# A fused scan, attention and expert kernel: one convolution tap and one gate moved, and the last image routed in two halves

## The edit

In the scan, the first of the three taps of VectorE that stood in place 4 moves to place 3, and in place 4 the last gate of the ending image moves from before the taps to after `chunk_in`, which multiplies the decay. In attention, the last image is routed as two units of four tiles, `U1` and `U2`. Statistics, normalising and the rest take the range of tiles of a unit, the first unit's statistics stand at step 15 of the last pair, and both units have steps of their own from there on. The scatters of the image before the last signal two semaphores, one for each half of the tiles, so that the first unit can write its rows when the first half is out. In the experts, the first group's weights are asked for ahead of the second group's rows.

```diff
-TAPS_AT = {0: ((0, range(0, 3)),), 1: ((0, range(3, 6)),), 2: ((0, range(6, 9)),), 3: ((1, range(0, 1)),),
-           4: ((1, range(1, 4)),), 5: ((1, range(4, 6)),), 6: ((1, range(6, 9)),)}
+TAPS_AT = {0: ((0, range(0, 3)),), 1: ((0, range(3, 6)),), 2: ((0, range(6, 9)),), 3: ((1, range(0, 2)),),
+           4: ((1, range(2, 4)),), 5: ((1, range(4, 6)),), 6: ((1, range(6, 9)),)}
...
-                        if has(n - 1) and j == 4:
-                            gate_z(n - 1, 3)
...
                         if 0 <= step < G:
                             chunk_in(step)
+                        if has(n - 1) and j == 4:
+                            gate_z(n - 1, 3)
...
+            ROUTED = [(b, 0, NC) for b in range(B - 1)] + [(B - 1, 0, NH1), (B - 1, NH1, NC)]
+            NU = len(ROUTED)
+            U1, U2 = NU - 2, NU - 1
...
-            T0, T1 = -NP, (NG_ + PAIRS + 1) * NP
+            T0, T1 = -NP, (NG_ + 1) * NP
+            LASTG = NG_ - 1
...
+                if (g, p) == (NG_, 0):
+                    yield "rows", B - 1, 0
+                if (g, p) == (NG_, 2):
+                    yield "route", U1
+                if (g, p) == (NG_, 7):
+                    yield "rank", U1
+                if (g, p) == (NG_, 9):
+                    yield "rows", B - 1, 1
+                if (g, p) == (NG_, 10):
+                    yield "route", U2
+                if (g, p) == (NG_, 12):
+                    yield "rank", U2
...
+                        if (g, p) == (LASTG, 16):
+                            deviations(U1)
+                        if (g, p) == (NG_, 14):
+                            deviations(U2)
+                        if (g, p) == (NG_, 15):
+                            for n in range(KINDS * NH1):
+                                scatter(U1, n)
+                        if (g, p) == (NG_, 16):
+                            for n in range(KINDS * NH1):
+                                scatter(U2, n)
...
+                        if (g, p) == (NG_, 0):
+                            copy_rows(B - 1, 0)
+                        if (g, p) == (NG_, 1):
+                            second_copy(U1)
+                        if (g, p) == (NG_, 2):
+                            exponents(U1)
+                        if (g, p) == (NG_, 9):
+                            copy_rows(B - 1, 1)
+                            second_copy(U2)
+                        if (g, p) == (NG_, 10):
+                            exponents(U2)
...
+                    def last_routing(g, p):
+                        if (g, p) == (LASTG, 15):
+                            statistics(B - 1, 0)
+                            aggregates(U1)
+                        if (g, p) == (LASTG, 18):
+                            normalise(U1, range(0, NH1))
+                        if (g, p) == (NG_, 1):
+                            peaks_off(U1)
+                        if (g, p) == (NG_, 2):
+                            choose(U1)
+                        if (g, p) == (NG_, 7):
+                            statistics(B - 1, 1)
+                            aggregates(U2)
+                        if (g, p) == (NG_, 8):
+                            place_rows(U1)
+                        if (g, p) == (NG_, 9):
+                            normalise(U2, range(NH1, NC))
+                        if (g, p) == (NG_, 10):
+                            peaks_off(U2)
+                        if (g, p) == (NG_, 11):
+                            choose(U2)
+                        if (g, p) == (NG_, 12):
+                            place_rows(U2)
...
                     rows_of(0)
+                    weights_of(0)
                     rows_of(1)
-                    weights_of(0)
```

More of the change, by code:

```diff
@@ L1095, in hybrid_kernel @@
                 peak_off expo_ready gate_step router_in routerT_ready routerT_copied consts2_made counts_cast below_made pads_clear
[L1096 removed]
+                both_ready before_ready rank_ready rank_drained rows_ready slots_ready scattered scattered_late
                 wn_in wT_made wT_high wT_split wT_out counts_ready table_ready""".split()}
@@ L1278, in low, with deviations @@
                                          ).then_inc(a["low_ready"], 1)
-                    def deviations(b):
-                        pool.wait_ge(r["mvb_ready"], b + 1)
+                    def deviations(u):
+                        b, c0, c1 = ROUTED[u]
+                        pool.wait_ge(r["mvb_ready"], u + 1)
                         if b:
                             pool.wait_ge(r["x2_ready"], b * NC)
-                        g_.tensor_tensor(rsb[:, :], mvb[:, :, 1], epst2[:, 0:1].to_broadcast([P, NC]), ALU.add).then_inc(r["veb_ready"], 1)
-                        pool.wait_ge(r["veb_ready"], b + 1)
-                        g_.tensor_tensor(rsb[:, :], rsb[:, :], mhalf2[:, 0:1].to_broadcast([P, NC]), ALU.pow).then_inc(r["rsb_ready"], 1)
@@ L1288, in scatter @@
-                    def scatter(b, n):
-                        c, k = n // KINDS, n % KINDS
+                        g_.tensor_tensor(rsb[:, c0:c1], mvb[:, c0:c1, 1], epst2[:, 0:1].to_broadcast([P, c1 - c0]), ALU.add
+                                         ).then_inc(r["veb_ready"], 1)
+                        pool.wait_ge(r["veb_ready"], u + 1)
+                        g_.tensor_tensor(rsb[:, c0:c1], rsb[:, c0:c1], mhalf2[:, 0:1].to_broadcast([P, c1 - c0]), ALU.pow
+                                         ).then_inc(r["rsb_ready"], 1)
@@ L1290, in scatter @@
+                    def scatter(u, n):
+                        b, c0, c1 = ROUTED[u]
+                        c, k = c0 + n // KINDS, n % KINDS
                         if n == 0:
[L1291 to L1294, removed]
+                            pool.wait_ge(r["slots_ready"], u + 1)
+                            pool.wait_ge(r["second_rows"], u + 1)
+                            pool.wait_ge(r["rows_ready"], u + 1)
+                            if u == 0:
@@ L1295, in scatter @@
                                 pool.wait_ge(routed_cleared, 16)
                         g_.indirect_dma_start(out=routed, out_offset=bass.IndirectOffsetOnAxis(ap=slot[:, k, c:c + 1], axis=0),
-                                              in_=rows[:, k, c, :], in_offset=None).then_inc(r["scattered"], 16)
+                                              in_=rows[:, k, c, :], in_offset=None
+                                              ).then_inc(r["scattered_late"] if b == B - 2 and c >= NH1 else r["scattered"], 16)
@@ L1434, in turn_rows, with route @@
                         last.then_inc(r["x2T_ready"], 1)
[L1436 to L1439, removed]
+                    def route(u):
+                        b, c0, c1 = ROUTED[u]
+                        to = side_bank(r["peak_off"], u + 1)
+                        pe.wait_ge(r["x2s_ready"], 2 * b + c1 // NH1)
+                        for c in range(c0, c1):
@@ L1440, in route, with rank @@
                             last = t.matmul(to[:, c * E:(c + 1) * E], x2s[:, c // NH1, c % NH1, :], routerT[:, :], start=True, stop=True)
                         last.then_inc(r["logits_ready"], 1)
-                    def rank(b):
-                        to = side_bank(r["rank_drained"], b + 1)
-                        pe.wait_ge(r["both_ready"], b + 1)
+                    def rank(u):
+                        b, c0, c1 = ROUTED[u]
+                        to = side_bank(r["rank_drained"], u + 1)
+                        pe.wait_ge(r["both_ready"], u + 1)
@@ L1446, in rank @@
                         pe.wait_ge(r["below_made"], 1)
[L1447 to L1453, removed]
+                        if u:
+                            pe.wait_ge(r["before_ready"], u)
@@ new lines, in rank @@
+                        t.matmul(to[:, c0 * E:c1 * E], below_bf[:, :], both[:, c0 * E:c1 * E], start=True, stop=False)
+                        for d in range(1, c1 - c0):
+                            t.matmul(to[:, (c0 + d) * E:c1 * E], ones_bf[:, :], both[:, c0 * E:(c1 - d) * E], start=False, stop=False)
+                        t.matmul(to[:, c0 * E:c1 * E].rearrange("p (c e) -> p c e", e=E), ones_bf[:, :],
+                                 before[:, u % 2, :].unsqueeze(1).to_broadcast([P, c1 - c0, E]), start=False, stop=True
@@ L1488, in _ @@
                             attend(T - LAG)
-                    pe.wait_ge(r["before_ready"], B)
+                    pe.wait_ge(r["before_ready"], NU)
                     pe.wait_ge(a["peak_found"], NG_ * NP)
-                    t.matmul(bank[3][:, 0:E], ones_bf[:, :], before[:, 0, :], start=True, stop=True).then_inc(r["counts_ready"], 1)
+                    t.matmul(bank[3][:, 0:E], ones_bf[:, :], before[:, NU % 2, :], start=True, stop=True).then_inc(r["counts_ready"], 1)
                 @block.scalar
@@ L1525, in copy_rows, with second_copy, exponents @@
                                       ).then_inc(r["x2s_ready"], 1)
-                    def second_copy(b):
```

(142 more changed lines are left out.)

16 lines of the change are left out of this document (3 added, 13 removed).

## The program it belongs to

```python
x = _L0_conv_ref(x, ...)        # layer norm, projection, depthwise 3x3 conv, chunked state-space scan, gate by silu(z), projection, + x
t = _to_tokens(x)
t = t + _L1_attn_ref(_ln_t(t), ...)                      # causal, 8 heads, 1024 tokens
t = t + _L1_ffn_ref(_ln_t(t), router_w, w1, w2, w3)
x = _from_tokens(t, x)

def _L1_ffn_ref(x, router_w, w1, w2, w3):                # 8 experts, top 2
    probs = softmax(flat @ router_w.T)
    topk_probs, topk_idx = top_k(probs, 2)
    topk_probs = topk_probs / (sum(topk_probs) + 1e-09)
    h = silu(flat @ w1[e].T) * (flat @ w3[e].T)
    out = sum over the two chosen e of gate[e] * (h @ w2[e].T)
```

## Where the time went without the edit

| what | value |
|---|---|
| time, median of 3 runs | 2321.7 us (2317.45 to 2323.29) |
| profiled execution: time, span | 2322.28 us, 2320.5 us |
| busy over the span | PE 2112.2 us (91%), DVE 1650.2 (71%), POOL 1528.0 (66%), ACT 1296.8 (56%) |
| scan, 250 to 350 us | PE busy 94.87 us, DVE 89.46, ACT 71.50, POOL 83.78 |
| from attention to experts, 1900 to 2000 us | PE busy 45.83 us, DVE 29.05, ACT 21.31, POOL 46.55 |
| experts, 2000 to 2150 us | PE busy 150.00 us, DVE 69.07, ACT 47.17, POOL 79.77 |

### Profiler output for the unedited kernel

The page is one execution under the profiler, slowest core; times in us unless marked ns, Lnnn a source line. Parts: engine busy times, 40 slices in busy tenths (PEclk is TensorE's granted clock), DMA queues, the critical chain, the costliest instruction groups (busy, mean ns, idle before and its releaser), DMA issues. The chain is left out here.

```text
span 2320.5 us, 39728 instructions
## 1 busy us (share of the span) xinstructions
PE 2112.2 (91%) x11827; PEld 1716.7 (74%) x11827; DVE 1650.2 (71%) x4246; ACT 1296.8 (56%) x2669; POOL 1528.0 (66%) x1444
## 2 busy tenths in 40 slices
PE   4699999999968999999999999999999992899993
PEld 2466666676747888888888888888888881788883
DVE  4778888888556777877887778777887762344444
ACT  3667676676414666666666666666666660233331
POOL 2678778888524666686785867868768675355551
PEclk9889899989878999999999999999999995899995
DMA  1950000000000010010010100101001000555545
GB/s 44 387 216 10 10 10 1 10 1 1 19 19 10 2 26 1 4 42 1 11 35 1 41 5 7 39 2 28 18 3 44 2 25 30 189 195 194 193 163 218
DMA packets 135401, 130.93 MB, mean 56 GB/s; under 512 B 82885, under 2 KB 101359, under 8 KB 135190
## 3 DMA queue, kind: packets, MB, share of 16 engines
q1 hardware_dynamic: 124950, 107.12, 15.1%
q0 software_dynamic: 9088, 17.07, 2.2%
q10 hardware_dynamic: 1152, 4.19, 0.4%
HBM read 64.78 MB, written 65.10 MB: 56 GB/s over the span
## 5 line engine op out<-in xcount | busy, mean ns | idle before, releaser
L1277 POOL TENSOR_TENSOR plo<-pf,phi 128x512 fp32r<-128x512 f32 (+1 forms) x640 | 751.9, 1186 | 339.4 <-ACT phi L1505 303.9
L1503 ACT ACTIVATE pf<-psum 128x512 f32<-128x512 f32 (+1 forms) x640 | 357.2, 558 | 412.7 <-PE psum L1338 307.4
L1505 ACT ACTIVATE phi<-psum 128x512 fp32r<-128x512 f32 (+1 forms) x640 | 355.0, 555 | 0.0
L1649 DVE CUSTOM_DVE_ANT_0 psum<-psum,ahead_wide 128x128 f32<-128x128 f32 (+3 forms) x512 | 247.0, 503 | 69.2 <-PE psum L1391 64.9
L1336 PE MATMUL psum<-phi,x_tok 128*128 128x512 f32 (+1 forms) x640 | 265.8, 415 | 5.6 <-POOL plo L1277 5.6
L1930 POOL DMA_INDIRECT chosen<-yg,xg x156 | 152.8, 979 | 153.5 <-DVE yg L2042 114.2
L1391 PE MATMUL psum<-xT,qT 128*128 128x512 f32 (+3 forms) x768 | 244.6, 346 | 4.9 <-DVE peak L1649 3.3
L1336 PE MATMUL psum<-qT,xT 128*128 128x512 f32 (+1 forms) x640 | 237.9, 372 | 2.1 <-ACT phi L1505 1.3
L1338 PE MATMUL psum<-phi,x_tok 128*128 128x512 f32 (+1 forms) x640 | 237.7, 371 | 0.0
L1337 PE MATMUL psum<-plo,x_tok 128*128 128x512 f32 (+1 forms) x640 | 237.6, 371 | 0.0
L1337 PE MATMUL psum<-qT,xT 128*128 128x512 f32 (+1 forms) x640 | 236.6, 370 | 0.0
(11 more groups left out here) (304 smaller groups left out, 5221.9 us busy)
## 6 DMA issues: line engine op xcount, KB each, us to landing
wg<-turned_w SPq DMA_DIRECT2D x39, 874.0 KB
routed<-empty SPq DMA_DIRECT2D x1, 34056.0 KB, 95.8
xg<-routed SPq DMA_DIRECT2D x39, 264.0 KB
qT<-nmax SPq DMA_DIRECT2D x512, 0.5 KB, 2.0
y<-chosen SPq DMA_DIRECT2D x8, 1024.0 KB, 10.3
turned_w<-wT SPq DMA_DIRECT2D x8, 874.0 KB, 4.5
x_in_sb<-in_x SPq DMA_DIRECT2D x8, 512.0 KB, 3.4
out<-o_st ACTq DMA_DIRECT2D x8, 512.0 KB, 5.8
```

The source lines that it names most:

```text
L1277: g_.tensor_tensor(plo[:, T % RP, 0:n], pf[:, T % RF, 0:n], phi[:, T % RP, 0:n].bitcast(F32), ALU.subtract).then_inc(a["low_ready"], 1)
L1503: s_.activation(pf[:, T % RF, 0:n], bank[T % RS][:, 0:n], ACT.Exp)
L1505: s_.activation(phi[:, T % RP, 0:n], bank[T % RS][:, 0:n], ACT.Exp).then_inc(a["high_ready"], 1)
L1649: last = v.tensor_tensor_reduce(out=source[:, col:col + n], in0=source[:, col:col + n], in1=ahead_wide[:, HALF - n:HALF], scale=1.0, scala ...
```

## Expected

In the scan the matmul engine and VectorE were taken as nearly full; before the experts, everything waits for the last image's additions, routing and sixteen serial scatters. 2321.7 - 10 - 2 = 2310 us, between 2301 and 2319.

## Measured

About level: a run takes 0.46% less time than it did.

The changed kernel took 2311.9 us (median of 7 runs, 2301.98 to 2318.38) where the kernel before took 2322.5 us beside it (7 runs, 2317.45 to 2323.29): the ratio is 0.9954, with a 95% interval of 0.9936 to 0.9972, so it is 10.6 us faster. The profiled execution took 2318.38 us, the slowest of the seven, and its span is 2316.7 us.

A forecast was written before the change was run, and what follows sets the result against it.

The forecast's parts named there:

- the part between attention and the experts: Between attention and the experts: routing in halves takes 8 x 1.27 = 10.1 us of scatters off the path.
- the scan: In the scan: filling the gate's wait in place 3 for eight images may bring some 2 us.
- The step that eight of sixteen scatters leave the path: Last image's scatters on GpSimd: the first eight are out before the second half's slots are ready, 10.1 us.
- these slots would come about when all slots came before: Last image's routing: 4 to 5 us saved and about 4 us added, so the second half's slots keep their time.
- VectorE's choice and GpSimd's deviations: Routing in halves: these go ahead of the last additions and the last low parts, put at about 4 us.
- the pause after the first scatter: GpSimd's scatters: the second came 3.15 us after the first had ended; this stall was left in.
- VectorE being busy with its table: Last image's scatters: the second came as VectorE finished its table, 3.15 us after the first had ended.
- room for a tap of 1.45 us: Scan, place 3: the gate waited 0.59 us for its tanh; filling that wait may bring some 2 us.
- the decay sooner in place 4: Scan, place 4: an earlier decay, counted within the scan's gain of some 2 us.
- the prediction's own rival: Place 3 grows by the whole tap, 11.6 us, and the seam gives only 5 us: about 2328 us; slower 0.06.
- The order of the expert loads: Start of the experts: the order of the first expert loads counted as zero.

## Afterwards

### Why the prediction was right, and where it was not

The forecast was 2310 us, 12 us less than before; measured were 2311.9 us, 10.6 us less. The sum came out because two of its terms were off in opposite directions: the part between attention and the experts gained more than forecast, the scan lost where it was to gain. That the total came so near is luck.

**The main cause: the last image's scatters hide behind its own routing.** With the routing in halves and the new load order, and the scan left as it was, the kernel took 2306.0 us against 2323.5 us (ratio 0.9922, 0.9909 to 0.9935), 17.5 us less (15.1 to 21.1 us by the interval). The profiles say the same without the scan: from the scan's last addition to the end of the span, six kernels with halves took 1632.8 to 1635.6 us, and the two without 1648.6 and 1650.5 us.

**The seam, from attention to the experts, was forecast at 10 us and measured at 15.1 us in the traces.** The step that eight of sixteen scatters leave the path was right, 8 x 1.27 = 10.1 us: the eighth starts at 1955.10 us and the second half's slots are ready at 1955.43. So was the step that these slots would come about when all slots came before: the first half's routing put the last addition 5.05 us later, the rest of the chain became 5.96 us shorter, and the slots came 0.91 us sooner. (The prediction laid the delay on VectorE's choice and GpSimd's deviations, at about 4 us; the matmul engine has a part in it too, as it waits 3.96 us for the first half's normalised tokens ahead of attention's last matmuls.) The term that was mis-sized is the pause after the first scatter, which the prediction left in. The second scatter came 4.18 us after the first before; with halves the pause stands in the first half, and behind the last slots the scatters run every 1.27 us, which is 2.9 us more. Writing the gates ahead of the slots brought 1.2 us more, by the traces; it was not run alone. The first eight scatters hide with little to spare: the eighth ends at 1956.06 us, 0.6 us after the second half's slots, so now GpSimd's sixteen scatters in a row are the bound, and not the second half's routing.

The prediction tied that pause to VectorE being busy with its table. The changed kernel does not bear this out: VectorE computes the same table there from 1956.09 to 1961.18 us, and the scatters beside it start every 1.26 to 1.32 us; and the pause after its own first scatter lasts until 1947.52 us, though VectorE has nothing to do from 1945.94 us on. In all six kernels with halves GpSimd idles 1.80 us after its first scatter, in the two without 3.14 us. What fills it stays open.

Between the end of the last scatter's row and the first load lie 4.19 us (1966.21 to 1970.40), before 4.12 us. The Trainium skill, "Perfetto Trace Analysis", section "DMA Instruction — SWDGE (GPSIMD)", says that such a record ends when the last descriptor is written and not when the data has moved. The gap in the two traces fits that; no run here shows what it is made of.

**The scan was forecast to gain 2 us and lost 6 to 10 us; here the sign was wrong.** The prediction saw VectorE's gate wait 0.59 us for its tanh in place 3 and took this as room for a tap of 1.45 us, with the decay sooner in place 4. (The wait is for the tanh, which ScalarE ends at 339.58 us, 0.10 us before the gate; the row itself names VectorE's own tap.) The decay did come sooner, 5.57 us after the start of place 4 (359.13 us) and not 7.47 us (349.95 us), but that did not pay. With the tap alone put back in place 4 the changed kernel took 2305.1 us instead of 2311.9 us; with the gate alone put back 2310.3 us; with both, 2306.0 us, so the two moves cost 5.9 us here. The tap costs 6.8 us, or 4.3 us with the gate in its old position, and the gate between nothing and 1.6 us, within what the runs can tell. Both moves alone, without the new routing, made the kernel 9.7 us slower (2333.2 against 2323.5 us). That is the kind of loss which the prediction's own rival named: place 3 was to grow by the whole tap, 11.6 us over eight images.

So it is shown which move costs. How it comes to 6 us is not; two things in the rows bear on it.

- Place 3 had no room. VectorE was busy for 8.1 to 8.5 of 8.98 to 9.80 us and the matmul engine for all of it. With the tap the step takes 10.9 to 11.0 us, with VectorE busy for 10.3 to 10.7 of it. The tap was mis-sized, too: it took 2.30 us there, running into two additions of GpSimd (3.12 us together), and 1.35 us when it was put behind the decay, where they have ended. The Trainium skill, "SBUF — State Buffer", section "SBUF: two separate sides", says that the two engines share a pair of ports, held for a whole instruction while the other is blocked; the pair of 2.30 and 1.35 us agrees with that.
- Place 4 gave nothing back. VectorE had 8.9 us of work in 9.1 us there and has 7.45 us now, but the step is 9.08 to 10.42 us. Here the moved gate is in the way: with the gate alone put back ahead of the taps, three of the same four steps took 8.00 to 8.18 us (granted clock 0.80 to 1.00) and the fourth 9.65 us. Yet that kernel took 2310.3 us, hardly less than 2311.9 us; the six other steps of an image took 54.79 us in its profile, against 53.98 us in that of the changed kernel. A shorter step in one place was not a shorter scan.

It does not matter where in place 3 the tap stands. Behind the gate of that place, so that the matmul engine no longer waits for this gate to free the bank it writes, the kernel took 2311.7 us; behind the decay as well, 2313.6 us. So neither of these two waits is the cause, though both stand out in the view of waits. The kernel with the tap back in place 4 and the gate still moved has 23.3 us of waits for the gate in its trace and is as fast as the one with the old scan.

**The order of the expert loads was counted as zero, and the two traces agree:** 7.87 us from the first load to the first expert matmul, before 7.94 us. It was not run alone.

Open stays how the loss of 1.9 us for each image in places 3 and 4 (the mean of their sum over five images goes from 18.72 to 20.61 us) becomes 6 to 10 us and not 8 x 1.9 = 15 us. The other six steps of an image give back 0.8 us in the profiled runs (54.78 to 53.98 us), and 8 x (1.9 - 0.8) = 8.8 us would fit; but the kernel with the old scan put back has 55.69 us there with the same scan as the kernel before, so one profile of each kernel, with its own course of the clock, cannot settle that. Open, too, is why the kernels with the tap in place 3 scatter more from run to run (2303 to 2321 us and 2305 to 2324 us in twelve runs each) than the kernel with the old scan (2302 to 2308 us in six) or with the tap alone put back (2296 to 2308 us in six).

### What to carry to other kernels

Where a serial issue (here 1.27 us for each scatter) follows a serial decision, split the decision: the first half's issue then hides behind the second half's decision, and the pause at its start goes with it. Here the two just matched, 10.4 us from the first scatter to the eighth and 11.0 us from the first half's slots to the second half's. Before work is moved into a stage, add up the busy time of every engine in that stage, not the one idle gap in the row where the work would go, and price the work by what runs on the other engines at that moment. A wait in the view of waits is a cost only if a run without it is faster; here the kernel with the longest new waits was as fast as the one without any.

### What the runs showed of the hardware that was not expected

The same instructions ran at different clocks in the first 130 us. From 70 to 88 us the matmul engine's rows start within 0.02 us of each other in the two traces, and then the matmul engine's clock rises in one and not in the other. These are sixteen small matmuls and eight of the first chunk's output in the kernel before:

```profile
88.30 1.85 PE L452 MATMUL psum<-inT,xn 128*128 128x8 f32 x16
...
98.96 0.98 PE L540 MATMUL psum<-tok,Ldec 128*128 128x32 f32 x8
```

and in the changed kernel:

```profile
88.41 3.42 PE L452 MATMUL psum<-inT,xn 128*128 128x8 f32 x16
...
102.01 1.75 PE L540 MATMUL psum<-tok,Ldec 128*128 128x32 f32 x8
```

The durations, nearly doubled, are the lower of the two levels, 1.2 instead of 2.4 GHz. The granted clock of the windows does not show it in this first stretch: from 88 to 99 us it reads 1.00 in the changed kernel, where the matmuls are slow, and 0.69 in the kernel before, where they are fast for a part of it; and from 62 to 88 us it reads 1.00 in both, while four matmuls of line 477 take 2.07 us (at 74.94 us in the kernel before) that take 1.03 us at 119.73 us. Here the level has to be read from the durations.

Because of the slower clock the first chunk's addition starts at 127.2 us instead of 119.9 us, 7 of the 12.5 us by which the profiled scan is longer. It is not the change's doing: with the tap in place 3 behind the gate the same addition came at 119.9 us, and with the tap behind the decay at 127.4 us. The Trainium skill, "TensorE: Matmul & The Clock Gate", section "Part 1: The HAM clock gate", says that the watch on the engine's activity runs freely and does not start anew with a kernel, so that one kernel warms up at different moments; the eight profiles, with 119.9 to 127.4 us for that addition, fit this. A single profile of this kernel can thus mislead by 7 us, more than the tap costs.
